# Absmax cleared in two parts, the first weight piece in four loads, and new places for the dequantising steps

## The diff under test

The clear of `absmax` is split in two (columns of the first scale part, then the rest), and stands behind the four small bias clears; each absmax load waits for its own part. The first absmax load has five half pieces and not one ahead of it. Each spread stands ahead of the first "scale" step that uses it, not ahead of the first "hold". Piece 0 comes in four block loads with a semaphore each. `LOADS` and the two tables of counts are new.

```diff
 for part in range(len(SCALE_PARTS)):
-    DVE_STEPS.insert(DVE_STEPS.index((CHUNK_PART.index(part), "hold")) if part else 0, (part, "spread"))
+    DVE_STEPS.insert(DVE_STEPS.index((CHUNK_PART.index(part), "scale")), (part, "spread"))
-ACT_COUNTS = (5, 2, 0, 9, 0, 1, 0, 3, 1, 0, 0, 2, 0, 1, 0, 6, 0, 0, 0, 2, 4, 0, 0, 6,
-    0, 0, 0, 6, 0, 0, 0, 4, 1, 0, 0, 2, 1, 4, 0, 1, 0, 7, 6, 3, 0, 0, 7, 0)
-DVE_COUNTS = (4, 0, 4, 8, 1, 2, 2, 0, 1, 4, 7, 0, 2, 4, 2, 5, 1, 4, 2, 0, 2, 0, 0, 2,
-    1, 5, 4, 7, 4, 1)
+ACT_COUNTS = (4, 0, 0, 3, 4, 4, 0, 1, 3, 0, 3, 1, 0, 0, 0, 3, 2, 1, 0, 5, 1, 0, 0, 7,
+    0, 0, 0, 2, 4, 0, 0, 4, 1, 0, 1, 1, 2, 3, 0, 6, 0, 2, 5, 3, 3, 0, 5, 0)
+DVE_COUNTS = (1, 0, 10, 1, 2, 3, 2, 0, 6, 0, 4, 4, 6, 0, 2, 5, 3, 2, 2, 0, 0, 0, 1, 4,
+    1, 3, 6, 2, 8, 2)
-LOADS = "xtcpspcpppcpgpcpsppcpppcpppcpppcppcpppcpppcpppcpppcpcppppsppccccccc"
+LOADS = "tcpppxpcpsppcpgppcpspcppcpppccpppcppcpppppcpccpppcpppcppcppccsppccc"
 def load_half_piece(n, half):
+    if n == 0:
+
+        for e in (2 * half, 2 * half + 1):
+            cols = slice((e - 2 * half) * D, (e - 2 * half + 1) * D)
+            sp.dma_start(piece[0][:, e, :], weights[0][half][:, cols]).then_inc(block_in[e], 16)
+        return
...
 def load_absmax(part):
-    sp.wait_ge(absmax_zero, 1)
+    sp.wait_ge(absmax_zero, 1 + part)
...
-nc.vector.memset(absmax[:, :], 0.0).then_inc(absmax_zero, 1)
 for i, part in enumerate(ACT_PARTS):
     nc.vector.memset(act_bias[:, i:i + 1], PARTS[part][1]).then_inc(bias_set, 1)
+for first, last in ((0, SCALE_PARTS[0][1]), (SCALE_PARTS[0][1], SCALES)):
+    nc.vector.memset(absmax[:, first:last], 0.0).then_inc(absmax_zero, 1)
...
 def piece_wait(n, half):
-    pe.wait_ge(piece_in[n % RING][half], 16 * (n // RING + 1))
+    pe.wait_ge(piece_in[n % RING][half], 16 * (n // RING + (n % RING != 0)))
...
-    if e % 2 == 0:
+    if i == 0:
+        pe.wait_ge(block_in[e], 16)
+    elif e % 2 == 0:
         piece_wait(i, e // 2)
```

More of the change, by code:

```diff
@@ L166, in build @@
         x_in, ctx_in, gates_in, out_done = sem("x_in"), sem("ctx_in"), sem("gates_in"), [sem(f"out_done{half}") for half in range(2)]
+        block_in = [sem(f"block_in{e}") for e in range(NE)]
         piece_in = [[sem(f"piece_in{i}_{half}") for half in range(2)] for i in range(RING)]
```

## What the kernel has to compute

```python
# per batch element: x, ctx are 128 x 512; 32 heads, 8 kv heads, head size 128; M = 1792
x = x + tanh(g_xattn) * attention(layernorm(x), ctx, Wq, Wk, Wv, Wd)   # causal mask
g = layernorm(x) @ dequant(gate_q, gate_absmax).T
u = layernorm(x) @ dequant(up_q, up_absmax).T
x = x + tanh(g_ffn) * (silu(g) * u) @ dequant(down_q, down_absmax).T
# dequant: NF4_CODE[q] * absmax of its block of 64; q is int32, 0 to 15
```

## Where the time went without the edit

| | before |
|---|---|
| median of 3 runs | 154.11 us (153.19 to 154.18) |
| profiled execution, its own time | 154.15 us |
| its span, slowest core | 152.4 us |
| spans of the 8 cores | 148.7 to 152.4 us |
| PE busy | 137.5 us (90%) |
| DVE busy | 117.7 us (77%) |
| ACT busy | 121.9 us (80%) |
| HBM read | 32.69 MB |
| PE waits for weight pieces, in total | 6.8 us |

### Its profile

The page is one execution under the profiler, slowest core; times in us unless marked ns, Lnnn a source line. Parts: engine busy times, 40 slices in busy tenths (PEclk is TensorE's granted clock), DMA queues, the critical chain, the costliest instruction groups (busy, mean ns, idle before and its releaser), DMA issues.

```text
span 152.4 us, 1991 instructions; the slowest of 8 cores (148.7 to 152.4 us)
## 1 busy us (share of the span) xinstructions
PE 137.5 (90%) x666; PEld 94.0 (62%) x666; DVE 117.7 (77%) x147; ACT 121.9 (80%) x191; POOL 2.5 (2%) x12
## 2 busy tenths in 40 slices
PE   4729889579999999999999999999499999999991
PEld 4629469438989679496784956447244444584450
DVE  5226794995786959799779887979791999999962
ACT  3057879936999999999999999986568999999600
POOL 3000100000000000000000000000100000000000
PEclk9996999999999999999999999999969999999999
DMA  4999999999999999999999999996000000000002
GB/s 141 170 294 306 320 315 314 333 333 330 333 329 319 328 312 320 324 295 347 334 310 325 315 325 316 334 326 241 13 4 0 0 2 0 0 0 0 0 0 69
DMA packets 9561, 33.07 MB, mean 217 GB/s; under 512 B 1208, under 2 KB 1464, under 8 KB 9536
## 3 DMA queue, kind: packets, MB, share of 16 engines
q1 hardware_dynamic: 9552, 32.95, 68.2%
HBM read 32.69 MB, written 0.26 MB: 216 GB/s over the span
## 4 chain that ended last, share of the span: by engine, by line
PE 79%; DMA 16%; DVE 1%; SPq 1%; issue 1%; DVEq 0%; ACT 0%
PE bank L555 20%; PE bank L614 17%; PE bank L590 16%; DMA piece<-weights 16%; PE bank L675 8%; PE bank L567 5%; PE bank L582 5%; PE bank L548 2%; PE bank L575 2%; PE bank L603 2%; PE bank L563 1%; PE bank L622 1%; DVE xs L501 0%; DVE xs L524 0%; PE bank L532 0%
## 5 line engine op out<-in xcount | busy, mean ns | idle before, releaser
L417 DVE SCALAR_TENSOR_TENSOR line<-line,held 128x1024 f32<-128x1024 f32 x21 | 25.7, 1224 | 10.9 <-ACT held L293 10.6
L555 PE MATMUL bank<-xn_t,piece 128*128 128x128 f32 x256 | 30.1, 276 | 1.6 <-DMA piece<-weights 0.9
L555 PEld LDWEIGHTS bank<-xn_t,piece 128*128 128x128 f32 x256 | 29.2, 192 | 2.1 <-DMA piece<-weights 1.1
L293 ACT ACTIVATE bent<-ff_w,act_bias 128x1024 f32<-128x1024 int32 x21 | 24.2, 1152 | 7.5 <-DMA ff_w<-ff_q 6.4
L293 ACT ACTIVATE held<-held,act_bias 128x1024 f32<-128x1024 f32 x21 | 24.2, 1151 | 3.1 <-DVE held L413 3.1
L614 PE MATMUL bank<-ff_w,xn_t 128*128 128x512 f32 (+1 forms) x64 | 26.3, 569 | 0.3 <-ACT xn_t L297 0.3
L421 DVE SCALAR_TENSOR_TENSOR line<-line,bent 128x1024 f32<-128x1024 f32 x21 | 25.6, 1220 | 1.0 <-POOL rstd L253 0.7
L590 PE MATMUL bank<-piece,o_t 128*128 128x512 f32 x56 | 26.3, 592 | 0.0
L430 DVE SCALAR_TENSOR_TENSOR ff_w<-line,absmax 128x1024 f32<-128x1024 f32 x21 | 25.6, 1220 | 0.1
L293 ACT ACTIVATE line<-ff_w,act_bias 128x1024 f32<-128x1024 int32 x21 | 24.2, 1151 | 0.0
L293 ACT ACTIVATE bent<-bent,act_bias 128x1024 f32<-128x1024 f32 x21 | 24.1, 1148 | 0.0
(11 more groups left out here) (59 smaller groups left out, 120.3 us busy)
## 6 DMA issues: line engine op xcount, KB each, us to landing
piece<-weights SPq DMA_DIRECT2D x40, 512.0 KB, 12.5
ff_w<-ff_q SPq DMA_DIRECT2D x21, 512.0 KB, 13.6
xs<-x SPq DMA_DIRECT2D x1, 256.0 KB, 2.9
ctx<-ctx_t SPq DMA_DIRECT2D x1, 256.0 KB, 3.4
out<-xs SPq DMA_DIRECT2D x2, 128.0 KB, 1.8
absmax<-ff_scales SPq DMA_DIRECT2D x2, 40.0 KB
absmax<-ff_scales SPq DMA_DIRECT2D x2, 32.0 KB
absmax<-ff_scales SPq DMA_DIRECT2D x2, 16.0 KB
```

What stands on the lines that cost most here:

```text
L293: nc.scalar.activation(dst[:, :], src, ACT.Prelu, bias=act_bias[:, i:i + 1], scale=slope, alpha=alpha).then_inc(done, 1)
L417: nc.vector.scalar_tensor_tensor(total, total, CEILING, held[c % 2][:, :], ALU.min, ALU.add).then_inc(summed, 1)
L555: mm = nc.tensor.matmul(bank[:, e * P:(e + 1) * P], w[:, e, k * P:(k + 1) * P], tokens[:, k, :], start=(k == 0), stop=(k == KT - 1))
```

## Measured

Slower: a run takes 1.0% more time than it did.

The changed kernel takes 155.33 us (median; 154.35 us the fastest), the kernel before 154.11 us. The two medians differ by 1.2 us (0.8%). The ratio is 1.0101, with a 95% interval of 1.0068 to 1.0134: the change makes the kernel about 1% slower. Many executions were disturbed on one die: ratios and mean spans leave them out, which also makes the ratio differ from that of the medians, and of one profile (the kernel before with four loads moved early) only cores 0 to 3 are read.

A forecast was written before the change was run, and what follows sets the result against it. Transfers bind up to 35 us, then TensorE and transfers are both full to 104 us. Two gains of 1.6 us, about 3.2 us, less 0.9 us, net 2.3 us of 154.1: 151.8 us, range 149.8 to 153.8.

The forecast's parts named there:

- what is given back: Before the last piece: 18 chunk loads ahead, not 14, 2.1 MB or 6.6 us of transfers; some waits between 45 and 100 us.
- the dequantising: VectorE's last scaling, ending at 146.51 us close to the last products, has to move forward too, as new step places allow.
- the 0.9 us: Amount taken off for the added chunk loads ahead of the last piece and the near dequantising, leaving 2.3 us net gain.
- the front's gain: Matmuls that start at 31.53 us, after the fifth weight piece, could start about 3.2 us sooner.
- The way to end slower that it named: Chunk loads ahead of late pieces make TensorE wait once or twice for over 3.2 us: 155.7 us; slower 0.08.
- the hole: Load queue, 2 to 6 us: a 3.04 us clear delays the absmax loads; 0.52 MB lacking, 1.6 us to gain.
- one chunk load fewer: Fifth weight piece has three chunk loads ahead of it instead of four: 0.52 MB less, another 1.6 us.
- The spreads: First spread leaves the head of VectorE's order; this lies in the wait that the loads set, so nothing extra counted.

## Looking back

### Why the prediction was wrong

Forecast were 151.8 us, 2.3 us faster; the median measured is 155.33 us, 1.2 us slower, and the ratio 1.0101.

**The main cause.** The new load order puts 18 chunk loads instead of 14 ahead of the last weight piece. That piece is issued at the same time as before, 86.9 us, but takes 16.7 us and not 9.8 us, and its second half lands at 104.5 us (core 5), while the last output product could use the piece from about 102 us on. Six of eight cores wait 0.8 to 1.3 us, and that product ends at 107.2 us instead of 105.5 us (medians). With only these four loads taken back behind the last pieces the kernel ran at 0.9985 (0.9947 to 1.0022) of the kernel before, against 1.0101 (1.0068 to 1.0134) with them: 1.15%, about 1.8 us. The two ratios are from different chips, the one without the loads from a chip that delivered 1.6% more by 100 us; but on a chip with the same supply as in the kernel before, the trace without them shows no wait either. So they are needed for the loss, as far as two chips can be compared. That they suffice alone is not shown: put into the kernel before they made three of four cores wait 0.7 to 1.2 us in one profile and none in another, on a chip that had delivered 1.5% more by 100 us (ratio 1.0072, 0.9983 to 1.0161). The kernel before had a margin of about 5 us there, and the four loads cost 6.6 to 6.9 us.

**A second cost.** The new places of the dequantising steps cost TensorE 0.6 us between the third and the fourth scores. With everything of the change but the load order the last output product waited for no piece and still ended at 107.05 us, on a chip that seems to account for 0.6 us of it, and the mean span of a core was 0.9 us (about 0.5 either way) above that of the kernel before on another chip; the four early loads alone made 0.2 us there. In the changed kernel this cost does not add to the wait for the last piece, if that piece's landing is set by the bytes ahead of it: it is part of how the lead was lost. How the loss divides between the two where the piece is not late is open.

**The step that failed: what is given back.** The prediction said that four more chunk loads would stand ahead of the last piece, 2.1 MB or 6.6 us of transfers, and for this and the dequantising it took off 0.9 us, a number with no row behind it. The 6.6 us were right (6.9 us measured); the 0.9 us was mis-sized: measured against the front's gain, 2.5 us of lead went until the eighth scores and 1.7 us more until the last output product ended, 4.2 us in all. What should have been compared is when the piece lands and when it is needed: 97.7 plus 6.6 us is 104.3 us, against a first use of its second half at about 103 us. The prediction charged the lead against such waits as if it would still be there; by the eighth scores it was zero, so the wait came on top. The way to end slower that it named (late pieces make TensorE wait once or twice for more than the 3.2 us won, 155.7 us) has the right place and very nearly the right time, but not by its sum: the waits for the last piece were 0.8 to 1.3 us, far under 3.2 us, and the rest of the lead had gone elsewhere. That 155.7 lies near 155.33 is luck.

**The lead in front.** The prediction let the matmuls after the fifth piece start about 3.2 us sooner, 1.6 us from closing a hole that the clear of the scales' buffer made in the load queue, and 1.6 us from one chunk load fewer ahead of that piece. The first scores came 2.5 us sooner. The sum was near by luck, as half of its reason was wrong. The 1.6 us for the hole did not come: with the clear split, the stretch from 2 to 6 us still moved 177 GB/s (189 before), and 1.97 MB had been delivered by 10 us in both. With the old load order and the split clear it was 1.95 MB. The queue did wait for the clear, but it had work out: it had issued 1.6 MB ahead of it (x, the context, a chunk and a half piece), of which 0.75 MB had arrived by 5 us. With the old order and everything else new the first scores came at 34.05 us, no sooner than before (33.5 us). So the lead needs the new order: one chunk load fewer, a later x and the rest of the front changed together; how it divides among them was not tried.

**The lead does not last.** The prediction took it for granted that a TensorE that starts earlier stays earlier, though it called the transfers full as well. The bytes delivered by 34, 90 and 100 us were the same within 0.5%, so each piece lands at a time that the bytes ahead of it set. 1.4 us of the lead went by the second scores, where TensorE now waits for the piece of the third q projection (0.5 to 1.9 us by core), and 0.7 us more between the third and the fourth. Of this stretch 0.6 us comes from the new step places: with everything of the change but the load order, the fourth scores came 10.0 us after the third instead of 9.4 us, with a wait of 0.35 us for ScalarE's copy of the transposed probabilities (p_t). The last 0.3 us went by the eighth scores. The prediction said that the new step places would let the dequantising move forward; VectorE's last scaling ends at 146.85 us and was at 146.51 us before (the slowest core of each), so it did not.

**The spreads.** The prediction counted nothing for moving the first spread (the copy of the scales to all partitions) from the head of VectorE's order. That holds only as long as the load of the scales comes early. With the new load order (its four late chunk loads put back) and the old places of spreads and steps VectorE waited 13.06 us for that load and the kernel took 1.044 times the time before: without the move the new order costs far more than it can win.

### What to carry to other kernels

Where the load queue is full from start to end, as here from about 10 to 103 us, a new order of loads moves waits rather than removing them, as far as these runs show. Write down for each late load the bytes ahead of it, divide by the measured rate, and compare the landing with the time of its first use, at the lead that is left there and not the one won in front. A view with no waits does not say how much margin there is; the time from issue to landing does (here 9.8 us, 5 us ahead of use). Loads that nothing needs for long, as the 15th to 18th chunk here, belong behind the last load that something is about to wait for.

### What the runs showed of the hardware

The transfers have a thin stretch between about 4 and 7 us (66 and 117 GB/s for two single microseconds on core 5 of the changed kernel) though the queue had issued over 2 MB by 5 us and only 0.6 MB had arrived. In every kernel tried, with either clear and in every order of the loads, only 1.8 to 2.3 MB had arrived by 10 us. The cause is open.

The same kernel on different chips differs by some 1.5% in the bytes delivered by 100 us (31.1 to 31.2 MB and 31.4 to 31.8 MB, in the kernel before with four loads moved early, one profile on each). In these two profiles the wait for the last piece was there on the first chip and gone on the second.

The granted clock falls to 0.50 for about 3.5 us on some cores (3 of 8 before, 4 of 8 in the changed kernel, none in one profile of the kernel with the four loads put back), shortly after TensorE has been idle 1.67 us between the last output product and the feed-forward part. Every core has that idle time, and not every core the fall. It costs 1.7 us (15.67 against 13.97 us for the same products), as much as the late piece, and what decides it is open. It can colour the comparison of the four loads: over the timed executions the mean granted clock was 0.990 with them and 0.993 without, a difference that over a span of 150 us is worth at most an estimated 0.5 us.
